# Three elementwise steps of a Mamba and mixture-of-experts block moved from VectorE to ScalarE, with centring folded into a matrix product

## The diff under test

Three steps of each unit move. `mean` and `tm` multiply by a centring matrix, the identity minus 1/128, in place of the matrix of 1/128, so the product is already the centred value; `xc` and `tc`, subtractions on VectorE before, are copies from PSUM on ScalarE. `vh`, the addition of `shift` to the gate's argument, goes from VectorE to ScalarE and no longer waits for `tb`. All slot numbers of all engines, `START` and `STRETCH` are new, so the order of steps on each engine is another one.

```diff
+for _name, _width in (("onesC", P), ("cenC", P), ("cw", 2 * P), ...
+    mat("cenC")[:] = np.eye(P) - 1.0 / C
@@ TensorE
-                    nc.tensor.matmul(G0[:, 0:w], m("onesC"), X[:, 0:w], start=True, stop=True)
+                    nc.tensor.matmul(G0[:, 0:w], m("cenC"), X[:, 0:w], start=True, stop=True)
...
-                    nc.tensor.matmul(G1[:, 0:w], m("onesC"), x1[:, q, 0:w], start=True, stop=True)
+                    nc.tensor.matmul(G1[:, 0:w], m("cenC"), x1[:, q, 0:w], start=True, stop=True)
@@ ScalarE
+                if name == "xc":
+                    act.wait_ge(*made(un, "mean"))
+                    nc.scalar.copy(xc[:, 0:w], G0[:, 0:w]).then_inc(on(un, name), 1)
...
+                elif name == "vh":
+                    act.wait_ge(*made(un, "fd"))
+                    nc.scalar.activation(vh[:, 0:w], G1[:, 0:w], ACT.Identity, bias=shift[:, 0:1]).then_inc(on(un, name), 1)
+                elif name == "tc":
+                    act.wait_ge(*made(un, "tm"))
+                    act.wait_ge(*made(un, "f3"))
+                    nc.scalar.copy(yc[:, 0:w], G1[:, 0:w]).then_inc(on(un, name), 1)
@@ VectorE
-                if name == "xc":
-                    dve.wait_ge(*made(un, "mean"))
-                    nc.vector.tensor_tensor(xc[:, 0:w], X[:, 0:w], G0[:, 0:w], ALU.subtract).then_inc(on(un, name), 1)
...
-                elif name == "vh":
-                    dve.wait_ge(*made(un, "fd"))
-                    dve.wait_ge(*made(un, "tb"))
-                    nc.vector.tensor_scalar(vh[:, 0:w], G1[:, 0:w], shift[:, 0:1], None, ALU.add).then_inc(on(un, name), 1)
...
-                elif name == "tc":
-                    dve.wait_ge(*made(un, "tm"))
-                    dve.wait_ge(*made(un, "f3"))
-                    nc.vector.tensor_tensor(yc[:, 0:w], x1[:, q, 0:w], G1[:, 0:w], ALU.subtract).then_inc(on(un, name), 1)
@@ slots of ScalarE (all other slots change as well)
-        gf2:-12.3785 gf3:-11.2024 tb:-6.6279 tln:-2.6532 trs:-2.3813 gexp:0.0968 gl0:0.563 gl1:1.6421 gl2:1.6447
...
+        vr:85.6237 gf0:87.4624 gf1:89.1243 gf2:90.6307 gf3:91.2918 tb:96.3448 vh:97.1302 tc:99.557 tln:100.7381
+        trs:100.7582 gexp:105.165 gl0:106.4297 gl1:106.5354 gl2:106.618 gl3:107.5053 gl4:107.7947 gl5:108.2311
...
-START = [25.15187, 57.22909, 89.29411, 121.34115, 153.44448, 185.49899, 217.52229, 249.52294, 281.53595]
-STRETCH = [1.00293, 0.99822, 0.99846, 0.99899, 1.00054, 1.00009, 0.99942, 0.99857, 0.99882]
+START = [-136.21987, -104.43845, -72.16673, -39.84117, -7.76601, 24.31556, 56.34276, 88.47996, 120.62221]
+STRETCH = [1.00032, 1.00365, 1.0022, 1.00036, 0.99982, 0.99947, 0.99921, 0.99807, 0.99391]
```

More of the change, by code:

```diff
@@ L41 @@
 MAT = {}
-for _name, _width in (("onesC", P), ("cw", 2 * P), ("ones32", P), ("ident", P), ("winx", P), ("winz", P), ("wxp", 4 * NS), ("wdlT", P),
+for _name, _width in (("onesC", P), ("cenC", P), ("cw", 2 * P), ("ones32", P), ("ident", P), ("winx", P), ("winz", P), ("wxp", 4 * NS), ("wdlT", P),
                       ("wdt", P), ("woutT", PAIRS * P), ("cen32", P), ("fc1", P), ("fc2T", P), ("Wo", P), ("Wg", E), ("b2", P),
@@ L59 @@
     SP: """
[L60 to L68, removed]
+        X:20.8697 T0:25.0696 T1:28.166 rows0:30.4214 B0:31.4348 B1:31.8894 B2:32.4745 C0:33.1823 B3:34.3509
@@ new lines @@
+        B4:36.1017 B5:37.0135 B6:37.8624 B7:38.3112 B8:40.7755 B9:40.777 C1:40.8201 C2:41.5429 C3:42.0949
+        B10:42.9312 C4:44.6335 C5:44.7086 C6:44.7548 B11:45.2367 B12:45.2479 C7:45.7354 C8:45.7379 rows1:45.9158
+        C9:47.3077 B13:47.5544 C10:47.8986 C11:47.9241 C12:48.0203 C13:48.9587 C14:48.9707 B14:49.052 B15:50.1703
+        C15:51.2086 B16:51.7511 C16:52.8132 C17:53.051 B17:53.3895 B18:54.2906 B19:54.6859 B20:55.1368 B21:55.1981
+        C18:55.6707 B22:55.8724 C19:55.9313 C20:56.2926 B23:56.5939 C21:57.0209 C22:57.2849 C23:57.8921 B24:58.6813
@@ L69 @@
+        B25:58.7817 B26:59.0992 B27:60.7483 C24:61.6192 B28:62.3116 C25:62.9951 C26:64.4677 B29:65.8275 C27:65.9915
+        B30:66.5483 C28:67.6726 C29:68.1309 B31:69.3982 C30:69.7991 C31:72.0044 res:78.2058 store:139.0805
     """,
     PE: """
-        mean:-71.4354 fold1:-71.1273 var:-69.7848 fold3:-66.265 wx0:-66.2252 xp0:-64.1427 dt0:-62.7899 wz0:-61.9414
-        wx1:-56.7836 xp1:-49.0662 dt1:-47.99 wz1:-43.5686 wo:-21.5182 vy:-17.2023 f0:-14.8383 f1:-9.9507 f2:-8.5584
-        f3:-7.823 fd:-6.9881 tm:-2.0226 tv:-0.6196 lg:1.1995 up0:1.8303 up1:2.0487 up2:2.6464 up3:3.4741 up4:3.6068
@@ L74 @@
[L74 to L78, removed]
@@ L79 @@
-        up25:28.4327 dn5q0:28.523 up26:28.8486 up27:29.2875 dn5q1:29.4875 dn5q2:29.9384 dn5q3:30.3245 up28:30.8714
-        up29:31.1803 dn6q0:31.1983 dn6q1:31.565 dn6q2:32.6005 dn6q3:32.7013 up30:32.8381 up31:32.9236 dn7q0:33.4619
-        dn7q1:33.5217 dn7q2:33.715 dn7q3:33.8145 turn:34.4874
+        mean:29.3376 fold1:32.3403 var:32.3616 fold3:34.0745 wx0:34.9556 xp0:37.1554 dt0:37.6075 wz0:40.3483
+        wx1:45.169 xp1:52.8397 dt1:54.4616 wz1:57.1775 wo:82.8106 vy:83.7269 f0:86.3638 f1:88.3914 f2:91.5617
@@ new lines @@
+        f3:93.1042 fd:97.3379 tm:100.0571 tv:100.8106 lg:101.5133 up0:105.0819 up1:105.1608 up2:105.9178
+        up3:106.1963 up4:106.4678 up5:106.5735 dn0q0:106.7007 up6:107.2073 up7:108.0483 dn0q1:108.3581
+        dn0q2:108.7715 dn0q3:109.0549 up8:109.4471 up9:109.7139 wT:109.7363 up10:109.8291 dn1q0:110.1671
+        up11:110.9727 up12:110.9907 dn1q1:111.1798 dn1q2:111.9857 dn1q3:112.075 up13:114.182 up14:114.225
+        dn2q0:115.2006 dn2q1:115.6002 dn2q2:115.6628 up15:116.4132 up16:117.1338 dn2q3:117.2241 up17:119.9261
@@ new lines @@
+        dn3q0:120.0331 up18:120.5431 up19:120.7097 dn3q1:120.8854 dn3q2:120.9632 dn3q3:121.2393 up20:122.0469
+        up21:122.9418 dn4q0:124.2004 up22:124.5666 up23:125.3542 dn4q1:125.8525 dn4q2:126.0984 up24:128.2223
+        up25:128.6668 dn4q3:129.2966 dn5q0:129.883 up26:130.0187 up27:130.4929 dn5q1:130.5581 dn5q2:130.6402
+        dn5q3:131.0643 up28:132.4028 up29:132.4369 dn6q0:132.6162 dn6q1:132.8908 dn6q2:133.0589 up30:133.2472
+        dn6q3:133.3642 up31:133.4992 dn7q0:134.9166 dn7q1:134.9493 dn7q2:135.0406 dn7q3:136.2829 turn:137.2221
@@ L82 @@
     """,
     ACTE: """
[L84 to L88, removed]
@@ L89 @@
-        a21:-41.1626 a22:-40.0247 a23:-37.5721 a24:-37.0072 a25:-36.926 a26:-34.2371 a27:-33.4649 a28:-33.1656
-        a29:-32.826 a30:-32.5665 a31:-31.8361 yc:-18.946 vl:-18.4968 vr:-17.5647 gf0:-14.2573 gf1:-12.7133
-        gf2:-12.3785 gf3:-11.2024 tb:-6.6279 tln:-2.6532 trs:-2.3813 gexp:0.0968 gl0:0.563 gl1:1.6421 gl2:1.6447
-        gl3:2.6242 gl4:2.7739 gl5:3.3997 gl6:4.0273 gl7:4.0442 gl8:7.1786 gl9:7.5757 gl10:8.7076 gl11:8.8613
-        wTev:10.1104 gl12:10.7682 gl13:10.8616 gl14:11.2105 gl15:14.7139 gl16:15.1155 gl17:18.7919 gl18:18.948
@@ L94 @@
-        gl19:19.4402 gl20:19.6463 gl21:20.538 gl22:20.8126 gl23:24.3913 gl24:25.622 gl25:26.3109 gl26:27.6354
-        gl27:28.7047 gl28:28.9521 gl29:29.1696 gl30:30.1777 gl31:30.4341
+        xc:27.467 lnv:29.9614 rs:31.2501 xn:32.8868 th0:35.0275 cv0:35.797 bc0:38.3843 ab0:39.7712 ex0:40.4131
+        mx0:40.6389 ln0:40.9527 tz0:43.637 a0:44.3313 a1:44.8222 a2:45.2232 a3:45.2338 a4:45.3968 cv1:46.4186
+        a5:46.7412 a6:47.0734 a7:48.3942 th1:50.0914 a8:51.3891 a9:52.5001 a10:52.6046 a11:52.7332 a12:52.7655
@@ new lines @@
+        a13:54.2736 bc1:54.764 ab1:55.4722 ex1:55.6644 a14:55.7415 mx1:55.9641 a15:56.2007 ln1:56.2608 tz1:58.5888
+        a16:59.927 a17:60.6164 a18:61.1545 a19:61.7891 a20:62.2552 a21:62.5549 a22:62.6649 a23:66.2607 a24:66.5534
+        a25:68.8805 a26:69.5122 a27:71.5699 a28:71.7057 a29:73.106 a30:73.3696 a31:74.1151 yc:84.2122 vl:85.452
+        vr:85.6237 gf0:87.4624 gf1:89.1243 gf2:90.6307 gf3:91.2918 tb:96.3448 vh:97.1302 tc:99.557 tln:100.7381
+        trs:100.7582 gexp:105.165 gl0:106.4297 gl1:106.5354 gl2:106.618 gl3:107.5053 gl4:107.7947 gl5:108.2311
@@ L96 @@
+        gl6:109.9099 gl7:110.0679 gl8:110.2962 gl9:110.2978 gl10:110.7842 gl11:113.767 wTev:113.7723 gl12:113.9534
+        gl13:114.4232 gl14:115.0774 gl15:118.99 gl16:119.3097 gl17:119.631 gl18:120.7203 gl19:121.0906 gl20:122.1388
+        gl21:122.3316 gl22:123.4417 gl23:123.4533 gl24:127.7138 gl25:127.8485 gl26:129.298 gl27:130.7553
+        gl28:132.0578 gl29:132.6257 gl30:133.7162 gl31:135.388
     """,
     DVE: """
-        xc:-75.4488 fold0:-70.3844 fold2:-69.0718 fold4:-68.5984 xs0:-67.3244 w0:-63.1236 dtt0:-61.864 zs0:-59.5233
@@ L99 @@
[L99 to L113, removed]
@@ L114 @@
-        out:34.8467
+        fold0:-251.7434 fold2:-108.1831 xs0:36.5484 w0:38.483 dtt0:40.328 fold4:40.7033 zs0:42.1711 u0:43.8618
+        b0:44.5181 b1:45.4512 h0:45.5013 h1:46.038 g0:46.0466 k0:46.2784 b2:46.4677 halo:47.1092 h2:47.1539
+        k1:47.4404 k2:47.474 b3:48.4933 h3:48.996 b4:49.2454 k3:49.3473 h4:49.7558 b5:49.8094 g4:49.8187 k4:50.2204
```

(48 more changed lines are left out.)

## The program it belongs to

```python
def _ln_c(v, eps=1e-06):            # over the 128 channels
    m = jnp.mean(v, axis=1, keepdims=True)
    s = jnp.var(v, axis=1, keepdims=True)
    return (v - m) / jnp.sqrt(s + eps)

# mixer, on 4 groups of 32 channels: selective scan with 16 states per inner channel
xz = x @ W_in.T;  xc, z = (xz[..., :DI], xz[..., DI:])
xc = silu(causal_conv4(xc) + b_conv)
x_dbl = xc @ W_xproj.T
dt = softplus(x_dbl[..., :RK] @ W_dt.T + b_dt)
h = exp(dt * A) * h + dt * Bm * xc          # along the tokens
y = (einsum('bdn,bn->bd', h, Cm) + xc * D_par) * silu(z)
ym = y @ W_outp.T
yn = gelu(layernorm(ym) @ W_fc1.T + b_fc1) @ W_fc2.T + b_fc2
y = silu(batchnorm((yn + skip_scale * xs) @ W_out.T))

x = x + mixer(_ln_c(x))
t = tokens(x)
t = t + moe(_ln_t(t))     # 8 experts, hidden 512, the two best gated by softmax of their logits
```

## Baseline

| | before |
|---|---|
| time, median of 3 | 892.76 us |
| the profiled execution's own time | 894.22 us |
| its span in the trace | 892.2 us |
| TensorE, busy | 748.6 us, 84% |
| VectorE, busy | 748.4 us, 84% |
| ScalarE, busy | 709.0 us, 79% |
| GpSimd, busy | 679.1 us, 76% |
| mean granted TensorE clock | 0.914 of full |

### Its profile

The page is one execution under the profiler, slowest core; times in us unless marked ns, Lnnn a source line. Parts: engine busy times, 40 slices in busy tenths (PEclk is TensorE's granted clock), DMA queues, the critical chain, the costliest instruction groups (busy, mean ns, idle before and its releaser), DMA issues. The chain is left out here.

```text
span 892.2 us, 12469 instructions
## 1 busy us (share of the span) xinstructions
PE 748.6 (84%) x3290; PEld 448.5 (50%) x3290; DVE 748.4 (84%) x1380; ACT 709.0 (79%) x1000; POOL 679.1 (76%) x589
## 2 busy tenths in 40 slices
PE   4531426568999989997999899989999999999998
PEld 2100111225556545663566446654566576667776
DVE  2299999998999999999899999999999767787121
ACT  2575645769998989999799899898989898997563
POOL 1179999988998999899897999889988655756000
PEclk9755555678999999999999999999999999999999
DMA  6567675657565847585728593767454615442000
GB/s 256 148 212 245 198 263 186 217 170 236 157 209 145 278 136 252 147 264 137 266 86 259 159 302 94 233 198 254 131 172 131 172 61 155 107 140 71 1 7 7
DMA packets 91798, 153.00 MB, mean 171 GB/s; under 512 B 10704, under 2 KB 28624, under 8 KB 91344
## 3 DMA queue, kind: packets, MB, share of 16 engines
q1 hardware_dynamic: 91728, 152.22, 54.1%
HBM read 143.76 MB, written 4.19 MB: 166 GB/s over the span
## 5 line engine op out<-in xcount | busy, mean ns | idle before, releaser
L742 POOL TENSOR_TENSOR h<-h,CR 128x512 f32<-128x512 f32 (+1 forms) x216 | 266.4, 1240 | 50.6 <-DVE carry L930 21.5
L571 PEld LDWEIGHTS PD<-W,hm 128*128 128x128 f32 x2048 | 252.7, 193 | 79.8 <-issue 62.7
L550 PE MATMUL PU<-tn,W 128*128 128x512 f32 (+1 forms) x576 | 262.4, 571 | 13.1 <-ACT hm L718 12.1
L571 PE MATMUL PD<-W,hm 128*128 128x128 f32 x2048 | 260.2, 278 | 6.8 <-DVE acc L1027 4.7
L752 POOL TENSOR_TENSOR yacc<-yacc,h 128x512 f32<-128x512 f32 (+1 forms) x216 | 256.1, 1187 | 8.5
L718 ACT ACTIVATE hm<-PU,vec 128x512 f32<-128x512 f32 (+1 forms) x288 | 178.2, 638 | 63.8 <-PE PU L550 62.6
L677 ACT ACTIVATE a<-dt,vec,negA 128x512 f32<-128x512 f32 (+1 forms) x288 | 201.6, 756 | 3.5 <-DVE h L924 2.1
L591 ACT ACT_TABLE_LOAD x141 | 180.9, 1283 | 2.6
L905 DVE TENSOR_TENSOR S<-U,BR 128x512 f32<-128x512 f32 (+1 forms) x288 | 173.0, 624 | 2.0
L550 PEld LDWEIGHTS PU<-tn,W 128*128 128x128 f32 x576 | 97.1, 193 | 108.6 <-ACT hm L718 60.1
L924 DVE TENSOR_TENSOR_SCAN h<-a,carry,S 128x512 f32<-128x512 f32 (+1 forms) x120 | 125.8, 1055 | 3.6 <-ACT a L677 2.5
(11 more groups left out here) (129 smaller groups left out, 785.8 us busy)
## 6 DMA issues: line engine op xcount, KB each, us to landing
BR<-rows SPq DMA_DIRECT2D x224, 256.0 KB, 4.9
CR<-rows SPq DMA_DIRECT2D x224, 256.0 KB, 5.2
BR<-rows SPq DMA_DIRECT2D x64, 128.0 KB, 3.6
CR<-rows SPq DMA_DIRECT2D x64, 128.0 KB, 3.5
W<-in_w SPq DMA_DIRECT2D x2, 2048.0 KB, 12.7
taps<-xn SPq DMA_DIRECT2D x14, 128.8 KB, 2.4
taps<-xn SPq DMA_DIRECT2D x14, 128.5 KB, 2.5
X<-in_x SPq DMA_DIRECT2D x7, 256.0 KB, 5.7
```

Source lines behind the costliest of these rows:

```text
L550: nc.tensor.matmul(PU[i % 2][:, 0:w], W1[:, e, c * P:(c + 1) * P], tn[:, q, 0:w], start=True, stop=True)\
L571: last = nc.tensor.matmul(PD[:, s * P:(s + 1) * P], hm[:, (FC * e + c) % NM, s * P:(s + 1) * P], W2[:, FC * e + c, :], start=c == 0, stop= ...
L742: nc.gpsimd.tensor_tensor(h[:, at, 0:un.size], h[:, at, 0:un.size], CR[:, i % RING, 0:un.size], ALU.mult)\
```

## Expected

VectorE's in-order queue was taken to bound the scan stage. Of 17.1 us taken off VectorE, about 3 fall in the tail and a quarter of the other 14 goes to waits: 892.8 - 10.5 = 882 us, between 868 and 900.

## Measured

New time over old: 0.9947, so faster.

The changed kernel takes 888.98 us (median of 20 runs, 883.07 to 894.16) against 894.14 us for the kernel before (20 runs, 890.30 to 897.43). The ratio is 0.9947 with a 95% interval of 0.9930 to 0.9965: 4.7 us faster, where 10.5 us were forecast. The profiled execution took 884.72 us (span 882.6 us), 4 us under its median, while the one before took 894.22 us (span 892.2 us), its median almost exactly.

The account below looks back on a forecast made before the run.

Parts of the forecast that it names:

- VectorE's queue sets the pace of the scan stage: Scan stage, up to about 700 us: VectorE's in-order queue sets the pace, working 98.17 of 100 us from 260 us.
- the tail is something else: From 760 us: VectorE works only 63.91 of 132 us, TensorE 123.13, so the tail belongs to the expert products.
- 17 us leave VectorE: Three operations per unit leave VectorE: 14.6 us for the seven long units, an estimated 2.5 for two short, 17.1 in all.
- 15 us come to ScalarE: ScalarE gets three PSUM reads per unit: 12.7 us for the long units, some 2.2 for the short, 15 in all.
- the table loads stay: On ScalarE in the steady state: eight switches to the Gelu table set per unit as before, 180.9 us of loads unchanged.
- The new order costs nothing by itself: All engines' new slots: read for table-set switches only; the forecast sum gave them no cost.
- three quarters of the 14 us of relief come back: VectorE before the tail: of 14 us freed there, a quarter goes to waits as ScalarE fills, leaving 10.5 us gained.
- The way to the other side: ScalarE's 27 copies each wait one microsecond more, delaying TensorE and VectorE, less 14 gained: about 906 us; chance of slower 0.25.

## Review

### Why the forecast was right in direction and wrong in size

The forecast was 10.5 us faster, the kernel is 4.7 us faster (ratio 0.9947, 0.9930 to 0.9965).

**VectorE's queue sets the pace of the scan stage, the tail is something else: right for the new order, not for the old one.** The forecast read this from VectorE's busy share alone, 98.17 of 100 us. From the last scan to the end it is 72.1 us before and 71.2 us after, so nearly the whole difference is made before that, as forecast. But VectorE's share is as high in every kernel that was run (578.2 of the 600 us from 60 to 660 us before, 577.5 after), and in the old order taking 12.7 us of work off VectorE brought 0.7 us. In the new order the same relief brought 9.6 us.

**17 us leave VectorE, 15 us come to ScalarE, the table loads stay: right.** The three steps took 17.3 us on VectorE; on ScalarE they take 15.4 us (13.0 for the long units, 2.4 for the short); there are 141 table loads in both.

**The new order costs nothing by itself, and three quarters of the 14 us of relief come back: the first half of this step failed.** The sum had no term for the new slots; they had been read for table loads only. With the new order and the three steps put back on VectorE the kernel took 1.0072 of its time (1.0048 to 1.0097), 6.4 us more. The second half holds in the new order only. With VectorE's three steps narrowed to two columns, 12.7 us less work, the kernel in its old order took 0.9992 of its time (0.9967 to 1.0016), 0.7 us less. In the new order the same narrowing took the time from 1.0072 to 0.9964, 9.6 us. So what an engine's microsecond is worth hangs on the order: three quarters of the relief come back in the new order, and next to none in the old one.

**The main cause of the measured 4.7 us is the pair of new order and moved steps.** The moved steps alone, in the old order, made the kernel slower, 1.0045 (1.0020 to 1.0070); the new order alone, with the steps put back on VectorE, 1.0072 (1.0048 to 1.0097); both together gave 0.9947. Told one way, the order costs 6.4 us and moving the steps in it brings 11.2 us, close to the 10.5 of the forecast; told the other way, moving costs 4.0 us and the new order brings 8.8 us. The forecast had the second term of the first way and no first term. In both of these kernels the places of the three steps in their queue were chosen by hand and no others were tried, so the 6.4 and the 4.0 us may be upper bounds of what either part costs by itself. Nor is the new order slower whatever VectorE has to do: with the three steps narrowed on VectorE in both orders, the new one has 0.9964 (0.9948 to 0.9981) and the old one 0.9992 (0.9967 to 1.0016).

**Why the old order gave the relief back is read from the traces, not isolated by a run.** With the moved steps alone, VectorE lost 17.3 us of steps and its busy time fell by 4.7 us (748.4 to 743.7). Its six steps with two inputs in SBUF took 103.7 us instead of 94.9, with the same work. Those of them that started while a GpSimd operation was running, about as many in each kernel (70 before, 72 with the moved steps alone), took 39.6 us more than the shortest of their kind and shape instead of 30.8. In the changed kernel the six take 90.6 us and VectorE's busy time fell by 18.7 us. The 13.1 us between 103.7 and 90.6 is more than the 8.8 us between the times of these two kernels. But the new order with the steps left on VectorE has short ones as well (92.7 us) and is the slowest of all, so the stretching is at most part of the explanation. No run took the stretching away with the order held.

The Trainium skill, page "SBUF — State Buffer", section "Who interferes with whom", says that a VectorE instruction with two SBUF inputs contends with a GpSimd instruction that reads SBUF. The same page of the Trainium skill, section "SBUF: two separate sides", says that whichever of the two starts first gets the pair of ports they share for the whole instruction. The trace agrees: a 128x512 step of this kind (`sl`, the product for the output gate) that started 0.03 us after a GpSimd add took 1.78 us, one that started near the end of an add 0.72 us, and the GpSimd add that followed took 1.72 and 1.75 us in place of 1.26 and 1.28 us.

**The way to the other side, ScalarE waits a microsecond before each of the 27 moved steps and holds up the rest: the wait came in part, the time hardly.** In the trace of the changed kernel ScalarE stood idle 15.8 us before the 27 moved steps, 0.6 us each, most of it before the first norm's copy (13.8 us). Yet their columns there cost about 2.9 us (0.9947 against 0.9915 with the steps narrowed on ScalarE, with intervals that overlap). In the old order the same steps cost 4.7 us more on ScalarE, at the places chosen by hand, than narrowed on VectorE (1.0045 against 0.9992). ScalarE's work alone didn't set the time there: three of its other steps narrowed in the old order, some 10 us of its work, brought 2.1 us (0.9976, 0.9958 to 0.9995).

### What to carry to other kernels

Where every engine follows a fixed order and several are over 90% busy, a move of work and a new order have to be judged as one thing: here either alone lost time and both together won some. Before freed time is counted as gained, look at the mean durations of the instructions that stay on the engine: on VectorE those with two SBUF inputs took up part of the freed time (8.8 of 17.3 us with the moved steps alone) by standing behind GpSimd's, and the busy share doesn't show it. A count of instructions done by a given time, or the start of the last instruction of the stage, shows progress where the busy share (96% in both kernels here) shows none.

### What the runs showed of the hardware that was not expected

The time of one and the same 128x512 VectorE step with two SBUF inputs went from 0.72 to 1.78 us with the moment of its start against a GpSimd operation, and the mean of the seven was 985 ns before, 1423 ns with the moved steps alone and 1171 ns in the changed kernel. The records of both engines count such standing as busy time: VectorE's 1.78 us and GpSimd's 1.72 us above are single instructions. In all eight kernels of this study VectorE works 577 to 583 us of the 600 between 60 and 660 us, whether 17 us of its work had been taken away or not.
